# Two split buffers instead of three for the generated weights, and the factor split one conversion earlier

## The chip, the cores and the metric

The kernel runs on one core of one Trainium2 chip. The metric is the device time of one execution in microseconds (us), as the median of three runs: 1328.25 us before, 1326.74 to 1329.64.

## The reference

The inputs are x (16 x 512 x 512, float32) and a condition vector of 512 values for each of the 16 batches. Three things are computed one after the other:

```
c   = layernorm(cond) * gamma + beta
h   = gelu(c @ W1 + bias1)                   # 16 x 512
w   = h @ W2 + bias2                         # 16 x 16384: W2 is 512 x 16384, 32 MB
a1, b1, a2, b2 = split(w, 4), each 16 x 512 x 8
u   = einsum(btd,bdr->btr, x, a2)
mid = gelu(x @ base_down + einsum(btr,blr->btl, u, b2))
v   = einsum(blr,btl->btr, b1, mid)
L0  = x + mid @ base_up.T + einsum(bkr,btr->btk, a1, v)
x1  = x + L0
h_t = tanh(x1_t @ Wx + b + h_(t-1) @ Wh)     # 512 steps, h_0 = cond
out = x1 + hs
```

The low-rank factors a1, b1, a2, b2 of each batch thus have to be generated from W2 before x1 can be computed.

## The kernel before

**The stages.** The program has a start, a stage that generates the factors, a short ramp, and the recurrence of 512 steps, beside which the dense products of the next chunk of 32 steps run. The change lies in the stage that generates the factors.

**The factor stage.** W2 is read in 32 pieces of 512 of its 16384 columns, called halves here, n = 0 to 31 (`HALVES`). Two halves, 2m and 2m + 1, make tile m, of which there are 16 (`W2_TILES`, `LAST` = 15). A half is 1024 KB and lands in a ring of four places (`work`, `RING` = 4). `load(e)` on SyncE's queue (SP) starts the transfer of half n as entry e = n + 2, once the low conversion of half n - 4 has read the place (`w2_lo`). So that TensorE works with the precision needed, a half is held as a high part and a low part in a split buffer `w2_s[n % 3]`, whose memory is that of three tensors which are needed only later: `act_s`, `mid_s`, `wx_s`. The steps for a half are

- the high copy, `w2_high(n)` on ScalarE (ACT, line 434): it needs the half in the ring and, from n = 3 on, that TensorE has used the buffer's former high part (`row_hi`) and that VectorE has made its former low part (`w2_lo`), both for half n - 3;
- the low conversion, `w2_low(n)` on VectorE (DVE, line 608), raw minus high, which needs the high copy and the former low part used (`row_mm`);
- on TensorE (PE, line 835) four row multiplications with the high part and four with the low part, which end in `row_hi` and `row_mm`;
- the row copy on ScalarE (line 473) from PSUM to `wrow`, which ends in `row_done`.

The steps for a tile m are `spread(m)` on TensorE (line 822), `factor(m)` on VectorE (the sum of line 625 and the bias adds of line 631), `turn(m)` on TensorE (line 810) for tiles 4 to 7 and 12 to 15, the high copy of the factor, `factor_high(m)` on ScalarE (line 463), and its low part, `split_factor(m)` on VectorE (line 638). For the tiles with a turn these two are 128x256 (wide), for the others 128x128 (narrow).

**The order.** Each engine works through its own list, written out in the code, and stops at a wait until the semaphore is there. ScalarE's list for step n of its loop is: high copy of half n + 2; for odd n from 5 on `factor_high(n//2 - 2)`; row copy of half n. So `factor_high` stands behind the high copy of a later half. VectorE's list for step n is: low conversion of half n; for even n from 6 on `split_factor(n//2 - 3)`; for even n from 4 on `factor(n//2 - 2)`. TensorE's list for step n is: high row multiplications, low ones, a spread at odd n, a turn at even n.

**The transfers of x.** SyncE's list has the 16 transfers of chunk 0 of x (line 304) behind the load of half 25 and ahead of that of half 26. The loads of Wx and Wh come after half 31.

**After the stage.** VectorE transposes x (line 661), and the last two factors, 14 and 15, are made among the first dense work.

Of the kernel before, what the change touches and what calls it, by code (L numbers as in the profile page):

```python
# [5 lines left out]
P = 128  # L6
# [4 lines left out]
ALU = mybir.AluOpType  # L11
# [3 lines left out]
RANK = 8  # L15
# [8 lines left out]
GROUPS = 2  # L24
REPS = 2
HI, LO = 0, 1
# [64 lines left out]
def build(nc: bass.Bass, x, cond, down, up, gamma, beta, w1, bias1, w2, bias2, wx, wh, b, y):  # L91
# [6 lines left out]
    GB = B // GROUPS  # L98
# [6 lines left out]
    with ExitStack() as ctx:  # L105
        def sb(name, shape, dt=F32):
            return ctx.enter_context(nc.sbuf_tensor(name, shape, dt))
# [4 lines left out]
        def sem(name):  # L112
            return ctx.enter_context(nc.semaphore(name))
# [4 lines left out]
        wx_s = sb("wx_s", [P, 2, KT, D], F32R)  # L118
# [19 lines left out]
        act_s = sb("act_s", [P, 2, KT, COLS], F32R)  # L138
        mid_s = sb("mid_s", [P, 2, KT, COLS], F32R)
# [21 lines left out]
        w_scale, fwd, inv = scl[:, 0:1], scl[:, 1:2], scl[:, 2:3]  # L161
        bs = sb("bs", [P, KT])

        w2_s = (act_s, mid_s, wx_s)
        w1_f = work[:, RING, :].rearrange("p (k n) -> p k n", k=KT)

        wrow = wh_s[0:2 * B].rearrange("b s k n -> b (s k n)").bitcast(F32).rearrange("b (s n) -> b s n", s=2)
# [8 lines left out]
        bias2T = sb("bias2T", [P, 4, KT, RANK])  # L176
# [40 lines left out]
        w2_hi = sem("w2_hi")  # L217
        w2_lo = sem("w2_lo")
        row_hi = sem("row_hi")
        row_mm = sem("row_mm")  # L220
# [38 lines left out]
        LAST = len(W2_TILES) - 1  # L259
# [6 lines left out]
        def arrived(eng, e):  # L266

            eng.wait_ge(ring_in[e % RING], 16 * (e // RING + 1))

        def w2_raw(n):  # L270

            return work[:, (W2_ENTRY + n) % RING, :]
# [9 lines left out]
        def factor_views(n):  # L282

            q, dt = W2_TILES[n]
            if q in (1, 2):
                return (fac[:, n % 2, :, 0].rearrange("p g b r -> p g (b r)"),
                        (b1_s if q == 1 else a2_s)[:, dt].rearrange("p g (s n) -> p s g n", s=2))
            return (turned(n).rearrange("p (g n) -> p g n", g=GROUPS),
                    (a1_s if q == 0 else b2_s)[:, :, :, dt * P:(dt + 1) * P])
# [131 lines left out]
        def _(act):  # L421
# [6 lines left out]
            def w2_high(n):  # L428

                arrived(act, W2_ENTRY + n)  # L430
                if n >= 3:
                    act.wait_ge(row_hi, n - 2)
                    act.wait_ge(w2_lo, n - 2)
                nc.scalar.copy(w2_s[n % 3][:, HI].rearrange("p k n -> p (k n)"), w2_raw(n)).then_inc(w2_hi, 1)

            w2_high(0)

            act.wait_ge(hT_mm, 1)
            act.wait_ge(vT_done, 1)
            for m in range(KT):  # L440
                h1 = bulk[:, 1, m * B:(m + 1) * B]
                nc.scalar.activation(hT[:, m, :], h1, ACT.Gelu, bias=vT[:, 2, m:m + 1])
                last = nc.scalar.activation(h_s[:, m, HI, :], h1, ACT.Gelu, bias=vT[:, 2, m:m + 1])
# [7 lines left out]
            up_high(0)  # L451
            up_high(1)
            w2_high(1)
            up_high(2)
            up_high(3)
# [9 lines left out]
            for n in range(HALVES):  # L465
                if n + 2 < HALVES:
                    w2_high(n + 2)
                if n >= 5 and n % 2:
                    factor_high(n // 2 - 2)
                act.wait_ge(row_mm, n + 1)  # L470
                if n >= 4:
                    act.wait_ge(fac_mm, n // 2 - 1)
                nc.scalar.copy(wrow[:, n // 2 % 2, n % 2 * 512:n % 2 * 512 + 512],
                               bulk[0:2 * B, BANK_ROW + n % 2, :]).then_inc(row_done, 1)
# [76 lines left out]
        def _(dve):  # L551
# [29 lines left out]
            for k in range(KT):  # L581
                last = nc.vector.tensor_scalar(cT[:, k, :], bulk[:, 0, k * B:(k + 1) * B], vT[:, 0, k:k + 1],
                                               vT[:, 1, k:k + 1], ALU.mult, ALU.add)
# [13 lines left out]
            for g in range(GROUPS):  # L597
                last = nc.vector.tensor_copy(mv[:, g], mask_i[0:P // 2, :].rearrange("p (b o) -> p b o", o=1)
                                             .broadcast_to([P // 2, GB, TC]))
            link(last)  # L600

            def w2_low(n):

                dve.wait_ge(w2_hi, n + 1)
                if n >= 3:
                    dve.wait_ge(row_mm, n - 2)
                dst = w2_s[n % 3].rearrange("p s k n -> p s (k n)")
                nc.vector.tensor_tensor(dst[:, LO], w2_raw(n), dst[:, HI].bitcast(F32),  # L608
                                        ALU.subtract).then_inc(w2_lo, 1)

# [7 lines left out]
            def factor(n):  # L618

                q, dt = W2_TILES[n]  # L620
                f = fac[:, n % 2]
                dve.wait_ge(fac_mm, n + 1)
                if n >= 2:
                    dve.wait_ge(fac_split, n - 1)
                nc.vector.tensor_reduce(fsum[:], rec[:, n % 2, 0:RANK * 2 * B].rearrange(
                    "p (r s b) -> p r b s", r=RANK, s=2), AX.X, ALU.add).then_inc(fsum_done, 1)
                dve.wait_ge(fsum_done, n + 1)
                pw = fsum[:].rearrange("p r (g b) -> p g b r", g=GROUPS)
                bias = bias2T[:, q, dt:dt + 1, :].rearrange("p (o a) r -> p o a r", o=1).broadcast_to([P, GROUPS, GB, RANK])
                for rep in range(REPS):  # L630
                    last = nc.vector.tensor_tensor(f[:, :, rep], pw, bias, ALU.add)
                last.then_inc(fac_done, 1)

            def split_factor(n):

                src, dst = factor_views(n)
                dve.wait_ge(fac_hi, n + 1)
                nc.vector.tensor_tensor(dst[:, LO], src, dst[:, HI].bitcast(F32), ALU.subtract).then_inc(fac_split, 1)

            w2_low(0)  # L640
            dve.wait_ge(hT_done, 1)
            nc.vector.tensor_tensor(h_s[:, :, LO, :], hT[:], h_s[:, :, HI, :].bitcast(F32),
# [6 lines left out]
            split_up(3)  # L649
            for n in range(2, HALVES):  # L650
                w2_low(n)
                if n >= 6 and n % 2 == 0:
                    split_factor(n // 2 - 3)
                if n >= 4 and n % 2 == 0:
                    factor(n // 2 - 2)
            split_factor(LAST - 2)

            def turn_x(n, k):

# [120 lines left out]
        def _(pe):  # L780
# [6 lines left out]
            for k in range(KT):  # L787
                last = nc.tensor.transpose(bulk[:, 0, (KT + k) * B:(KT + k + 1) * B], cn[:, 0, k * P:(k + 1) * P],
                                           ident[0:B, 0:B])
# [3 lines left out]
            for m in range(KT):  # L793
                for k in range(KT):
                    last = nc.tensor.matmul(bulk[:, 1, m * B:(m + 1) * B], w1_f[:, k, m * P:(m + 1) * P], cT[:, k, :],
                                            start=(k == 0), stop=(k == KT - 1))
# [3 lines left out]
            for k in range(KT):  # L800
                for n in range(KT):
                    last = nc.tensor.transpose(bulk[:, BANK_UP[k], n * P:(n + 1) * P],
                                               up_f[:, n, k * P:(k + 1) * P], ident[:])
                last.then_inc(up_tr, 1)

            def turn(n):

                pe.wait_ge(fac_done, n + 1)
                for g in range(GROUPS):
                    last = nc.tensor.transpose(turned(n)[:, g * P:(g + 1) * P],  # L810
                                               fac[:, n % 2, g].rearrange("p e b r -> p (e b r)"), ident[:])
                last.then_inc(fac_tr, 1)

            def spread(n):


                pe.wait_ge(row_done, 2 * n + 2)
                if n >= 2:
                    pe.wait_ge(fac_split, n - 1)
                wv = wrow[:, n % 2, :].rearrange("b (d r) -> b d r", r=RANK)  # L820
                for r in range(RANK):
                    last = nc.tensor.transpose(rec[:, n % 2, r * 2 * B:(r + 1) * 2 * B], wv[:, :, r],
                                               ident[0:2 * B, 0:2 * B])
                last.then_inc(fac_mm, 1)

            pe.wait_ge(h_split, 1)
            for n in range(HALVES):
                for part, ready, done in ((HI, w2_hi, row_hi), (LO, w2_lo, row_mm)):
                    pe.wait_ge(ready, n + 1)
                    if part == HI and n < 2:  # L830
                        pe.wait_ge(up_split, n + 1)
                    elif part == HI:
                        pe.wait_ge(row_done, n - 1)
                    for k in range(KT):
                        last = nc.tensor.matmul(bulk[0:2 * B, BANK_ROW + n % 2, :], h_s[:, k].rearrange("p s b -> p (s b)"),
                                                w2_s[n % 3][:, part, k, :], start=(part == HI and k == 0),
                                                stop=(part == LO and k == KT - 1))
                    last.then_inc(done, 1)
                if n >= 3 and n % 2:
                    spread(n // 2 - 1)  # L840
                if n >= 4 and n % 2 == 0 and W2_TILES[n // 2 - 2][0] in (0, 3):
                    turn(n // 2 - 2)
# [141 lines left out]
```

## Time and profile before

| | before |
|---|---|
| median of 3 runs | 1328.25 us |
| the profiled execution's own time | 1328.25 us |
| its span | 1326.5 us |
| TensorE busy, matmul | 1260.3 us (95%) |
| VectorE busy | 981.9 us (74%) |
| ScalarE busy | 702.6 us (53%) |
| granted TensorE clock, mean | 0.978 |
| packets of the kernel's DMA queue q1 | 72.49 MB, 24.2% of 16 engines' span |

The span is the time between the first and the last instruction that the profile shows; the execution's own time is 1.75 us longer. Busy shares are means over all stages. The page also cuts the span into 40 slices of 33 us; in the DMA line the first four read 8998, and from the sixth on it is mostly 1 or 2, so the stage in the first 135 us is the one in which the transfers matter.

### The profile page before, as it was taken

The page shows a single profiled execution, that of the slowest core. Times are in us where ns is not written, and L with a number is a line of the kernel's source. Part 1 is how long each engine was busy: PE and PEld are TensorE (multiplying, and loading weights), DVE is VectorE, ACT ScalarE, POOL GpSimd, SP SyncE. Part 2 cuts the span into 40 slices and gives each one's busy share as a digit, 9 for nine tenths or more (in the row PEclk, how much of TensorE's full clock was granted, in tenths as well). Part 3 has the DMA queues.
Part 4 walks back from the last instruction along what each step waited for, and adds up shares of the span by engine and source line. Part 5 has one row for each costly group of instructions (what it writes and reads, how often), then busy time and mean ns, then how long its engine had stood idle before and what let it go on. Part 6 is the DMA issues. An engine that isn't in the chain of part 4 may idle for free.

```text
span 1326.5 us, 49268 instructions
## 1 busy us (share of the span) xinstructions
PE 1260.3 (95%) x20268; PEld 1015.6 (77%) x20268; DVE 981.9 (74%) x3723; ACT 702.6 (53%) x2499; POOL 266.5 (20%) x525
## 2 busy tenths in 40 slices
PE   6886989999999999999999999999999999999995
PEld 4443768888888888888888888888888888888764
DVE  5895557777777878787878787777778787877564
ACT  5775325555555555555555555555555555545442
POOL 1000102222222222222222122222222222222111
PEclk8897989999999999999999999999999999999998
DMA  8998210121221112121312121212211121102021
GB/s 294 327 308 275 46 21 10 27 41 28 35 34 27 29 31 35 28 41 18 50 18 47 23 42 27 40 28 34 34 27 29 32 34 26 27 2 34 2 35 33
DMA packets 292271, 75.63 MB, mean 57 GB/s; under 512 B 273072, under 2 KB 273088, under 8 KB 292048
## 3 DMA queue, kind: packets, MB, share of 16 engines
q1 hardware_dynamic: 292048, 72.49, 24.2%
q8 instruction: 160, 2.62, 0.9%
q14 instruction: 63, 0.52, 0.2%
HBM read 55.68 MB, written 16.78 MB: 55 GB/s over the span
## 4 chain that ended last, share of the span: by engine, by line
PE 76%; DVE 9%; ACT 7%; DMA 4%; issue 2%; SPq 2%; POOL 0%; DVEq 0%; POOLq 0%; ACTq 0%
PE bulk L861 39%; PE rec L882 29%; PE bulk L850 4%; PE bulk L864 4%; DMA work<-in_L_cond_W_dram 4%; ACT hf L529 3%; DVE z L724 2%; DVE act_s L699 2%; ACT rec L481 1%; SPq L304 1%; DVE act_s L608 1%; DVE work L694 1%; ACT act_s L508 1%; ACT both L496 1%; DVE mid_s L608 1%
## 5 line engine op out<-in xcount | busy, mean ns | idle before, releaser
L882 PEld LDWEIGHTS rec<-hs,wh_s 128*128 128x128 f16 x16352 | 442.8, 96 | 141.7 <-DVE hs L732 138.1
L529 ACT ACTIVATE hf<-z,scl 128x32 f32<-128x32 f32 x1024 | 273.8, 315 | 500.4 <-DVE z L724 496.1
L882 PE MATMUL rec<-hs,wh_s 128*128 128x32 f16 x16352 | 493.2, 177 | 13.0 <-ACT rec L481 10.6
L417 POOL TENSOR_TENSOR work<-work,hf 128x64 f32<-128x64 f32 x512 | 255.6, 499 | 909.1 <-DVE hs L732 909.1
L724 DVE TENSOR_REDUCE z<-rec 128x32 f32<-128x96 f32 x1024 | 229.8, 255 | 124.2 <-PE rec L882 105.0
L729 DVE TENSOR_SCALAR hs<-hf 128x32 f16<-128x32 f32 x1024 | 181.4, 177 | 106.6 <-ACT hf L529 106.6
L732 DVE SCALAR_TENSOR_TENSOR hs<-hf,hs 128x32 f16<-128x32 f32 x1024 | 196.8, 192 | 35.3
L861 PE MATMUL bulk<-mid_s,up_s 128*128 128x512 f32 x768 | 218.2, 407 | 0.0
L861 PE MATMUL bulk<-act_x,down_s 128*128 128x512 f32 x768 | 217.9, 407 | 0.0
L861 PE MATMUL bulk<-act_s,wx_s 128*128 128x512 f32 x768 | 206.5, 406 | 0.0
L481 ACT ACTIVATE rec<-work 128x32 f32<-128x32 f32 x1024 | 183.9, 210 | 0.0
L861 PEld LDWEIGHTS bulk<-act_s,wx_s 128*128 128x128 f32 x768 | 135.4, 189 | 22.2
L861 PEld LDWEIGHTS bulk<-act_x,down_s 128*128 128x128 f32 x768 | 132.4, 189 | 17.7
L861 PEld LDWEIGHTS bulk<-mid_s,up_s 128*128 128x128 f32 x768 | 132.1, 189 | 17.4
L513 ACT ACTIVATE work<-bulk,bs,scl 128x512 f32<-128x512 f32 x64 | 48.0, 776 | 22.8 <-PE bulk L861 22.4
L699 DVE TENSOR_TENSOR act_s<-work,act_s 128x512 fp32r<-128x512 f32 x64 | 44.2, 690 | 14.2 <-ACT act_s L508 14.2
L690 DVE TENSOR_TENSOR mid_s<-gel,mid_s 128x512 fp32r<-128x512 f32 x64 | 44.5, 695 | 7.8 <-ACT mid_s L503 7.8
L694 DVE SCALAR_TENSOR_TENSOR work<-work,bulk 128x512 f32<-128x512 f32 x64 | 43.6, 681 | 7.6 <-PE bulk L864 6.2
L508 ACT CAST act_s<-work 128x512 fp32r<-128x512 f32 x64 | 38.7, 604 | 14.8 <-DVE work L694 14.8
L864 PE MATMUL bulk<-rank_s,a_s 128*128 128x256 f32 x256 | 46.1, 293 | 0.0
L502 ACT ACTIVATE gel<-bulk 128x512 f32<-128x512 f32 x64 | 37.9, 593 | 14.8 <-PE bulk L864 12.3
L864 PE MATMUL bulk<-rank_s,b_s 128*128 128x256 f32 x256 | 45.7, 291 | 0.0
(118 smaller groups left out, 974.1 us busy)
## 6 DMA issues: line engine op xcount, KB each, us to landing
work<-in_L_cond_W_dram SPq DMA_DIRECT2D x33, 1024.0 KB, 7.6
work<-in_x_dram SPq DMA_DIRECT2D x256, 64.0 KB, 3.5
out_dram<-work SPq DMA_DIRECT2D x256, 64.0 KB, 2.4
work<-in_L_cond_base_up_dram SPq DMA_DIRECT2D x1, 1024.0 KB, 5.9
work<-in_L_cond_base_down_dram SPq DMA_DIRECT2D x1, 1024.0 KB, 7.7
work<-in_L_cond_Wx_dram SPq DMA_DIRECT2D x1, 1024.0 KB, 6.8
work<-in_L_cond_Wh_dram SPq DMA_DIRECT2D x1, 1024.0 KB, 5.9
bias2T<-in_L_cond_bias_dram SPq DMA_DIRECT2D x4, 16.0 KB, 3.5
```

Of the source, the lines that this page charges most:

```text
L417: nc.gpsimd.tensor_tensor(xs, xs, hf[:, t % 4], ALU.add).then_inc(sum_done, 1)
L481: nc.scalar.activation(R[f][:, :, PARTS, :], xw[:, c % 2].rearrange("p k (b t) -> p k b t", t=TC)[:, f * HT:(f + 1) * HT, :, t], ACT.Copy) ...
L529: nc.scalar.activation(hf[:, t % 4, half], z[:, half], ACT.Tanh, scale=inv).then_inc(tanh_done, 1)
L694: nc.vector.scalar_tensor_tensor(out=x1[n % 3][:, m], in0=x1[n % 3][:, m], scalar=2.0, in1=bulk[:, BANK_OUT[m], :], op0=ALU.mult, op1=ALU. ...
L699: nc.vector.tensor_tensor(act_s[:, LO, m], x1[n % 3][:, m], act_s[:, HI, m].bitcast(F32), ALU.subtract).then_inc(x1lo_done, 1)
L724: nc.vector.tensor_reduce(z[:, f * HT:(f + 1) * HT], R[f].rearrange("p m j b -> p m b j"), AX.X, ALU.add).then_inc(z_done, 1)
L729: nc.vector.tensor_scalar(hs[:, half, 0, :], hf[:, t % 4, half], H_SCALE, None, ALU.mult).then_inc(hi_done, 1)
L732: nc.vector.scalar_tensor_tensor(out=hs[:, half, 1, :], in0=hf[:, t % 4, half], scalar=H_SCALE, in1=hs[:, half, 0, :], op0=ALU.mult, op1=A ...
L850: last = nc.tensor.matmul(bulk[:, out_bank, g * GC:(g + 1) * GC], fac_s[:, k, g, :], src[:, a, k, g * GC:(g + 1) * GC], start=(k == g == a ...
L861: mm = nc.tensor.matmul(bulk[:, banks[m], :], w_s[:, w, k, m * P:(m + 1) * P], src[:, a, k, :], start=(i in starts), stop=(i in ends), ski ...
L864: mm = nc.tensor.matmul(bulk[:, banks[m], k * GC:(k + 1) * GC], rank_f[:, -1 - p, k, m * P:(m + 1) * P], rank_s[:, k * GC:(k + 1) * GC], s ...
L882: last = nc.tensor.matmul(R[fo][:, m, 0:PARTS, :], wh_s[:, q, k, n * P:(n + 1) * P], hs[:, k, :, :], start=(m == k == q == 0), stop=(k == ...
```

## The change

The split buffers of the halves become two, `act_s` and `mid_s`, and every wait that guards one goes from "three halves ago" to "two halves ago". `split_factor` of tile m is put behind the low conversion of half 2m + 5 rather than of 2m + 6. The bias adds of `factor` are written as four operations of 64 elements rather than two of 128. (The old call of `split_factor(LAST - 2)` after the loop becomes the one in its last step.)

```diff
-        w2_s = (act_s, mid_s, wx_s)
+        w2_s = (act_s, mid_s)
...
                 arrived(act, W2_ENTRY + n)
-                if n >= 3:
-                    act.wait_ge(row_hi, n - 2)
-                    act.wait_ge(w2_lo, n - 2)
-                nc.scalar.copy(w2_s[n % 3][:, HI].rearrange("p k n -> p (k n)"), w2_raw(n)).then_inc(w2_hi, 1)
+                if n >= 2:
+                    act.wait_ge(row_hi, n - 1)
+                    act.wait_ge(w2_lo, n - 1)
+                nc.scalar.copy(w2_s[n % 2][:, HI].rearrange("p k n -> p (k n)"), w2_raw(n)).then_inc(w2_hi, 1)
...
                 dve.wait_ge(w2_hi, n + 1)
-                if n >= 3:
-                    dve.wait_ge(row_mm, n - 2)
-                dst = w2_s[n % 3].rearrange("p s k n -> p s (k n)")
+                if n >= 2:
+                    dve.wait_ge(row_mm, n - 1)
+                dst = w2_s[n % 2].rearrange("p s k n -> p s (k n)")
...
-                bias = bias2T[:, q, dt:dt + 1, :].rearrange("p (o a) r -> p o a r", o=1).broadcast_to([P, GROUPS, GB, RANK])
+                bias = bias2T[:, q, dt:dt + 1, :].broadcast_to([P, GB, RANK])
                 for rep in range(REPS):
-                    last = nc.vector.tensor_tensor(f[:, :, rep], pw, bias, ALU.add)
+                    for g in range(GROUPS):
+                        last = nc.vector.tensor_tensor(f[:, g, rep], pw[:, g], bias, ALU.add)
...
             for n in range(2, HALVES):
                 w2_low(n)
-                if n >= 6 and n % 2 == 0:
-                    split_factor(n // 2 - 3)
                 if n >= 4 and n % 2 == 0:
                     factor(n // 2 - 2)
-            split_factor(LAST - 2)
+                if n >= 5 and n % 2:
+                    split_factor(n // 2 - 2)
```

On VectorE before, from the low conversion of half 5 (into `wx_s`) to that of half 7 (into `mid_s`); `a_s` is the split factor, `fac` the factor:

```order
L608 TENSOR_TENSOR wx_s<-work,wx_s 128x2048 [waits row_mm,w2_hi]
L608 TENSOR_TENSOR act_s<-work,act_s 128x2048 [waits row_mm,w2_hi]
L638 TENSOR_TENSOR a_s<-fac,a_s 128x2x64 [waits fac_hi]
L625 TENSOR_REDUCE fsum<-rec 128x128 [waits fac_mm]
L631 TENSOR_TENSOR fac<-fsum,bias2T 128x2x64 [waits fsum_done]
L631 TENSOR_TENSOR fac<-fsum,bias2T 128x2x64
L608 TENSOR_TENSOR mid_s<-work,mid_s 128x2048 [waits row_mm,w2_hi]
```

The same piece of VectorE's list now, half 5 in `mid_s`, half 6 in `act_s`, half 7 in `mid_s`:

```order
L608 TENSOR_TENSOR mid_s<-work,mid_s 128x2048 [waits row_mm,w2_hi]
L639 TENSOR_TENSOR a_s<-fac,a_s 128x2x64 [waits fac_hi]
L608 TENSOR_TENSOR act_s<-work,act_s 128x2048 [waits row_mm,w2_hi]
L625 TENSOR_REDUCE fsum<-rec 128x128 [waits fac_mm]
L632 TENSOR_TENSOR fac<-fsum,bias2T 128x64 [waits fsum_done]
L632 TENSOR_TENSOR fac<-fsum,bias2T 128x64 x3
L608 TENSOR_TENSOR mid_s<-work,mid_s 128x2048 [waits row_mm,w2_hi]
```

The split with its wait for `fac_hi` has moved from behind the low conversion of half 6 to ahead of it, and two bias adds have become four.

On ScalarE before, steps 4 and 5 of its loop, with the high copies of halves 6 and 7:

```order
L434 CAST act_s<-work 128x2048 [waits w2_lo,row_hi,ring_in0]
L473 COPY wh_s<-bulk 32x512 [waits fac_mm,row_mm]
L434 CAST mid_s<-work 128x2048 [waits w2_lo,row_hi,ring_in1]
L463 CAST a_s<-fac 128x2x64 [waits fac_done]
L473 COPY wh_s<-bulk 32x512 [waits fac_mm,row_mm]
L434 CAST wx_s<-work 128x2048 [waits w2_lo,row_hi,ring_in2]
```

The same steps now:

```order
L434 CAST act_s<-work 128x2048 [waits w2_lo,row_hi,ring_in0]
L473 COPY wh_s<-bulk 32x512 [waits fac_mm,row_mm]
L434 CAST mid_s<-work 128x2048 [waits w2_lo,row_hi,ring_in1]
L463 CAST a_s<-fac 128x2x64 [waits fac_done]
L473 COPY wh_s<-bulk 32x512 [waits fac_mm,row_mm]
L434 CAST act_s<-work 128x2048 [waits w2_lo,row_hi,ring_in2]
```

Nothing has moved on ScalarE; the names of the waits are the same and their counts are one higher: the copy of half 7 waited for the low conversion of half 4 and now waits for that of half 5. The factor's high copy (L463) still stands behind it.

## Rows read from the trace of the kernel before

**Rows 1.** The page: the chain of work that ended last, by engine.

```profile
PE 76%; DVE 9%; ACT 7%; DMA 4%; issue 2%; SPq 2%; POOL 0%; DVEq 0%; POOLq 0%; ACTq 0%
```

**Rows 2.** Windows: length, PE, PEld, DVE, ACT, POOL busy, PE clock, DMA share, GB/s.

```profile
60.00:70.00 10.00, 8.99 (x47) 4.90 (x46) 9.22 (x12) 8.20 (x9) 0.00 (x0) 1.00 0.95 320
```

**Rows 3.** Timeline, ACT and DVE, 59.9 to 67.9: start, length, instruction.

```profile
59.99 1.90 ACT L434 CAST mid_s<-work 128x2048 fp32r<-128x2048 f32 x1 [1.56 <-DMA work<-in_L_cond_W_dram]
...
61.80 0.29 ACT L463 CAST a_s<-fac 128x128 fp32r<-128x128 f32 x1
...
62.12 0.29 DVE L638 TENSOR_TENSOR a_s<-fac,a_s 128x128 fp32r<-128x128 f32 x1 [0.71 <-ACT a_s L463]
62.33 0.42 DVE L625 TENSOR_REDUCE fsum<-rec 128x128 f32<-128x256 f32 x1
...
62.79 0.67 DVE L631 TENSOR_TENSOR fac<-fsum,bias2T 128x128 f32<-128x128 f32 x2
63.37 2.29 DVE L608 TENSOR_TENSOR mid_s<-work,mid_s 128x2048 fp32r<-128x2048 f32 x1
...
65.56 2.29 DVE L608 TENSOR_TENSOR wx_s<-work,wx_s 128x2048 fp32r<-128x2048 f32 x1
```

**Rows 4.** Timeline, ACT and DVE, one wide tile near 81.

```profile
80.61 0.36 ACT L463 CAST b_s<-rec 128x256 fp32r<-128x256 f32 x1
...
81.01 0.42 DVE L638 TENSOR_TENSOR b_s<-rec,b_s 128x256 fp32r<-128x256 f32 x1
...
81.35 0.41 DVE L625 TENSOR_REDUCE fsum<-rec 128x128 f32<-128x256 f32 x1
```

**Rows 5.** Timeline, conversions of halves 5, 7 (high copy), 21 and 31.

```profile
36.60 2.28 DVE L608 TENSOR_TENSOR wx_s<-work,wx_s 128x2048 fp32r<-128x2048 f32 x1
...
40.56 1.91 ACT L434 CAST mid_s<-work 128x2048 fp32r<-128x2048 f32 x1 [0.33 <-DMA work<-in_L_cond_W_dram]
...
88.99 2.28 DVE L608 TENSOR_TENSOR act_s<-work,act_s 128x2048 fp32r<-128x2048 f32 x1
...
131.60 2.27 DVE L608 TENSOR_TENSOR mid_s<-work,mid_s 128x2048 fp32r<-128x2048 f32 x1
```

**Rows 6.** Page, DMA issues: half loads, KB, us to landing.

```profile
work<-in_L_cond_W_dram SPq DMA_DIRECT2D x33, 1024.0 KB, 7.6
```

**Rows 7.** Timeline, SyncE's issues of x and the ScalarE copies after them.

```profile
91.71 14.45 SPq L304 DMA_DIRECT2D work<-in_x_dram  x16
...
106.20 16.67 SPq L358 DMA_DIRECT2D work<-in_L_cond_W_dram  x6
...
114.12 1.90 ACT L434 CAST wx_s<-work 128x2048 fp32r<-128x2048 f32 x1 [12.40 <-DMA work<-in_L_cond_W_dram]
...
116.83 1.91 ACT L434 CAST act_s<-work 128x2048 fp32r<-128x2048 f32 x1 [0.33 <-DMA work<-in_L_cond_W_dram]
...
134.85 10.12 SPq L304 DMA_DIRECT2D work<-in_x_dram  x16
```

**Rows 8.** Lines by form, VectorE: an operation of 128x64.

```profile
L642 DVE TENSOR_TENSOR h_s<-hT,h_s 128x64 fp32r<-128x64 f32 x1 | 0.2, 211 | 0.0
```

**Rows 9.** Chain of waits in order of time: bias adds after the stage.

```profile
137.55 0.64 DVE fac L631 x2
```

**Rows 10.** Timeline, TensorE's row multiplications; idle time before in brackets.

```profile
23.78 3.59 PE L835 MATMUL bulk<-act_s,h_s 128*32 128x512 f32 x8 [4.04 <-DVE up_s L615]
...
38.94 1.12 PE L835 MATMUL bulk<-wx_s,h_s 128*32 128x512 f32 x4 [0.95 <-DVE wx_s L608]
...
46.30 1.54 PE L835 MATMUL bulk<-mid_s,h_s 128*32 128x512 f32 x4 [1.91 <-DVE mid_s L608]
...
48.78 3.62 PE L835 MATMUL bulk<-wx_s,h_s 128*32 128x512 f32 x8
```

**Rows 11.** Waits, 20 to 150: total us, times, longest us.

```profile
DVE b_s L638 <- ACT b_s L463: 5.0, 5, 1.5
...
DVE a_s L638 <- ACT a_s L463: 2.0, 3, 0.7
```

More of the change, by code:

```diff
@@ L835, in _ @@
                         last = nc.tensor.matmul(bulk[0:2 * B, BANK_ROW + n % 2, :], h_s[:, k].rearrange("p s b -> p (s b)"),
-                                                w2_s[n % 3][:, part, k, :], start=(part == HI and k == 0),
+                                                w2_s[n % 2][:, part, k, :], start=(part == HI and k == 0),
                                                 stop=(part == LO and k == KT - 1))
```

## The prediction

> **What bounds the kernel now.** I read the chain of waits first. Its shares by engine show TensorE with 76% and the transfers with 4% [rows 1]: most of the span is the recurrence, which the change doesn't touch, so all depends on when the factor stage ends. The windows then show that stage: between 60 and 70 us the DMA engines are busy at 0.95 and VectorE at 9.22 of 10 us, ScalarE at 8.20 [rows 2]. The reader is to see two things close to their limit, the transfers ahead. The timeline gives the rhythm. The low conversion of half 5 begins at 36.60 and that of half 21 at 88.99 [rows 5]: 52.39 us for 8 pairs of halves, 6.55 us for a pair, 2 MB. VectorE needs less for a pair: from its split at 62.12 on it works without a gap to the end of the second low conversion at 65.56 + 2.29 [rows 3], 5.73 us. So the pair is paced by the ring's transfers, and VectorE has some 0.8 us to spare. After the stage TensorE takes over without a pause worth the name, so I let a delay of the stage's last low conversion (it ends at 131.60 + 2.27 = 133.87 [rows 5]) reach the end in full: the ramp's loads of Wx and Wh and its x transfers hang on the same conversions and move with it.
>
> **The two waits together.** Taken alone, each is harmless. Two buffers: the high copy of half n + 2 now waits for the low conversion of half n, and then takes 1.90 us on ScalarE, while VectorE has the low conversion of n + 1 (2.19 us from start to next start [rows 3]) to do; that would hide it. The earlier split: before, it had a whole low conversion between it and its high copy, and even so VectorE waited for it at times (5.0 and 2.0 us in all [rows 11]). Together they make a line that nothing runs beside: the low conversion of an odd half n ends; only then the high copy of n + 2 may start; `factor_high` is queued behind that copy; VectorE stands at the split, which waits for `factor_high`; and the low conversion of n + 1, whose data has long been there, is queued behind the split. TensorE and the ring wait for that low conversion in turn.
>
> **One pair, step by step.** From the end of the low conversion of an odd half n to that of n + 2: semaphore to the next engine 0.06 (the low conversion of half 5 ends at 38.88 [rows 5], TensorE starts at 38.94 [rows 10]); high copy's start to `factor_high`'s start 1.81 (59.99 to 61.80); to the split 0.32; to the next VectorE instruction 0.21; low conversion to the next instruction 2.19; sum to first bias add 0.46; two bias adds 0.58 (62.79 to 63.37); low conversion 2.29 (all [rows 3]); and two more bias adds, 0.26, priced below. Sum 7.92 + 0.26 = 8.18 us. For a wide tile the copy to the split is 0.40 and the split to the next 0.34 [rows 4], 0.21 more: 8.39. Other things that could end later: the transfer of half n + 2 is issued when the low conversion of n - 2 ends, one pair earlier, and lands 7.6 us after issue [rows 6], so it is there just in time, and with the pairs longer than 6.55 us the queue ahead of it gets shorter.
>
> **The bias adds.** Two of 128 elements take 0.58 us, 0.29 each. The nearest row of 64 elements is 0.211 us long where the split of 128 is 0.29 [rows 8, 3]: 0.08 less for 64 elements less. So four of 64 take 4 x 0.21 = 0.84, 0.26 more. Bounds: 4 x 0.13 = 0.52, if they follow each other 0.08 closer than the row's length as the long adds do (0.67 - 0.29 = 0.38 long, 0.29 apart), that is 0.06 less than before; and 4 x 0.29 = 1.16, 0.58 more, if size doesn't count. I take 0.26, nearest to the row. It is on the line in each pair, and covered before by VectorE's 0.8 us to spare.
>
> The Trainium skill (Perfetto Trace Analysis, Optimizing Scalar/DVE Operations) counts about 60 ns of engine time for each VectorE operation on SBUF beside its elements, and half of a profiled length as overlapped with the next; by it two more operations with the same elements would cost an estimated 0.12 us a factor, 0.14 less than my price, some 2 us less over the stage. The spacing of 0.29 in the trace for 128 elements is longer than that page would make it, so I stay with the rows.
>
> **The start.** Up to half 5 nothing is late: transfers set the pace and the first split stands behind it. `factor(0)` costs 0.26 more, so the low conversion of half 5 ends at 39.14. The high copy of half 7 starts when its transfer lands, 40.56 [rows 5]; from there the pair runs as above without its 0.06: half 7 ends at 40.56 + 8.12 = 48.68. Three narrow pairs (to half 13) and four wide ones (to half 21) follow: 48.68 + 3 x 8.18 + 4 x 8.39 = 106.78. Before it was 88.99 + 2.28 = 91.27. That is 15.5 us late.
>
> **The gap at the x transfers.** Before, SyncE issues x at 91.71, 0.44 after that conversion, and is at it for 14.49 us until 106.20; half 26 is there at 114.12, 7.92 later, half 27 at 116.83, 2.71 later [rows 7]. ScalarE stands 12.40 us idle in front of it. One would expect this gap to swallow part of the delay. It doesn't, since SyncE reaches the x transfers only when the low conversion of half 21 is done: the gap moves along. Within it VectorE has halves 22 to 25 to do, which take 2 x 8.2 = 16.4 us instead of some 14, still less than 14.49 + 7.92. At its end a new wait comes in: the split is now ahead of the low conversion of half 26, and its high copy is behind the high copy of half 27. So, with X for the x issues: 106.78 + 0.44 + X + 7.92 + 2.71, then 1.81 + 0.32 + 0.21 to the low conversion of half 26, 2.19 + 0.46 + 0.84 to that of 27, 2.29 to its end. For X the trace has 14.49 here, with three halves under way, and 10.12 for the 16 of the next chunk [rows 7]. There will be fewer halves under way, so I take 12.5. Half 27 ends at 138.47. Then one narrow and one wide pair: 138.47 + 8.18 + 8.39 = 155.04. Against 133.87 that is 21.2 us.
>
> **After the stage.** Factors 14 and 15 are on the path (the two adds of one are a piece of 0.64 us of the chain [rows 9]): 2 x 0.26 = 0.5.
>
> **TensorE's clock.** The row multiplications of a part take 1.12 us for four at the high clock (2.4 GHz) [rows 10], but 3.59 for eight at the low one (1.2 GHz). After 1.91 us without work at 46.30 the clock falls, and the eight at 48.78 take 3.62 [rows 10]. In the new pair TensorE waits twice for about 1.3 us. At the high clock it keeps up: the high part of n + 2 is used about 1 us before the low conversion of n + 2 ends, 0.5 us for tiles with a turn. At the low clock it ends 0.4 us after it, or 0.8 with a turn, and holds the next high copy up by so much. With 6 narrow and 5 wide pairs that is between 0 and 6.4 us; some stretches at low clock being likely, I add 2.
>
> **Sum.** 21.2 + 0.5 + 2 = 23.7. The profiled execution took 1328.25 us (span 1326.5 and 1.75 around it), which is also the median shown. 1328.25 + 23.7 = 1352.
>
> **The rivals.**
> 1. TensorE becomes the bound at half clock. For it: its waits get longer, and eight multiplications at 0.45 us with a spread fill 8.6 us a pair, more than 8.18. Against: a TensorE that is always at work has got its high clock back each time in the trace. Price: 6.4 instead of 2, so 1356 to 1357. The Trainium skill (TensorE: Matmul & The Clock Gate, What's actually happening) has the low clock as the default and activity as what releases it; a stage with a third of idle time speaks for this rival, and the window at 1.00 in rows 2 was one with 8.99 of 10 us busy.
> 2. Nothing changes: `factor_high` is done by the time VectorE gets to the split, and the pairs stay at the 6.55 us of the transfers: 1328 to 1329. For it: ScalarE is the less busy engine and VectorE has 0.8 us to spare. Against: the wait's count and ScalarE's order leave no way for it.
> 3. Faster. The pairs stay at 6.55, and the split made earlier ends the 7.0 us of waits at it [rows 11]; that is worth nothing at the transfers' pace, but the x issues run with less beside them and take 10.12 instead of 14.49, and the load of half 26 goes out 4.4 us earlier: 1324. It decides if the pair stays below 6.55 + 4.4/8 = 7.1 us. Against it is the same as against rival 2.
>
> **How the numbers follow.** Forecast 0.82, rival 1 0.12, rival 2 0.03, rival 3 0.03. The forecast's own bounds: X between 10.12 and 14.49 gives -2.4 to +2; bias adds between -0.06 and 0.58 in 13 places on the path give -4.2 to +4.2; the clock -2 to +4.4. They seldom fall together: 1345 to 1360, which takes in rival 1. What a measurement can tell from no change is about 0.2%, 2.7 us. Slower 0.95, same 0.02, faster 0.03.
>
> **What would show it.** In the timeline after: VectorE idle some 2.3 us in each pair just ahead of L639, ended by ScalarE's L463 (in sum about 13 x 2.3 = 30 us of waits), and then a low conversion without a wait; the high copy starting 0.06 us after an odd low conversion ends; the DMA share near 0.95 x 6.55/8.2 = 0.76; last low conversion ending near 155; bias adds 0.21 us apart. The forecast is wrong if pairs are at 6.5 to 7 us (rivals 2 and 3), if the high copy is started by TensorE's row multiplications (rival 1), or if the stage ends 20 us later and the recurrence begins at the old time.

## The result and the profile after

The changed kernel takes 1350.32 us (median of 4 runs, 1348.88 to 1352.69) against 1328.95 us of the kernel before in the same runs. The ratio is 1.0166, with a 95% interval of 1.0143 to 1.0187: 21 us slower. The profiled execution was the slowest of the changed kernel's, 1356.64 us with a span of 1354.9, so its trace shows some 6 us more than a typical run; where that matters it is said.

The page, its first two sections and the chain of work that ended last, by engine (the longer form of [rows 1]):

```profile
PE 1273.1 (94%) x20268; PEld 1019.6 (75%) x20268; DVE 983.7 (73%) x3755; ACT 702.6 (52%) x2499; POOL 266.6 (20%) x525
...
DVE  5665754778787878777777778787878787877564
...
DMA  8777611113121212121212212111222121202021
...
PE 76%; DVE 9%; ACT 7%; issue 3%; DMA 3%; SPq 1%; POOL 0%; DVEq 0%; POOLq 0%; ACTq 0%
```

VectorE does the same work as before (983.7 us against 981.9), in a longer stage. The stretch of high transfer shares is now five slices long, at 8 down to 6, where it was four at 8 and 9.

The timeline shows why. VectorE's part, from the low conversion of half 11 to that of half 13; start, length, instruction, in brackets the idle time ahead and what ended it:

```profile
65.75 2.29 DVE L608 TENSOR_TENSOR mid_s<-work,mid_s 128x2048 fp32r<-128x2048 f32 x1
70.28 0.29 DVE L639 TENSOR_TENSOR a_s<-fac,a_s 128x128 fp32r<-128x128 f32 x1 [2.24 <-ACT a_s L463]
70.49 2.29 DVE L608 TENSOR_TENSOR act_s<-work,act_s 128x2048 fp32r<-128x2048 f32 x1
72.69 0.42 DVE L625 TENSOR_REDUCE fsum<-rec 128x128 f32<-128x256 f32 x1
73.15 0.78 DVE L632 TENSOR_TENSOR fac<-fsum,bias2T 128x64 f32<-128x64 f32 x4
73.84 2.29 DVE L608 TENSOR_TENSOR mid_s<-work,mid_s 128x2048 fp32r<-128x2048 f32 x1
```

ScalarE's part of the same time, with the high copies of halves 13, 14 and 15:

```profile
68.15 1.90 ACT L434 CAST mid_s<-work 128x2048 fp32r<-128x2048 f32 x1 [0.98 <-DVE mid_s L608]
69.96 0.29 ACT L463 CAST a_s<-fac 128x128 fp32r<-128x128 f32 x1
...
72.89 1.90 ACT L434 CAST act_s<-work 128x2048 fp32r<-128x2048 f32 x1 [2.16 <-DVE act_s L608]
...
76.96 1.91 ACT L434 CAST mid_s<-work 128x2048 fp32r<-128x2048 f32 x1 [1.60 <-PE bulk L835]
```

The reader is to see one line that changes engine and never overlaps. The low conversion of half 11 ends at 65.75 + 2.29 = 68.04. At 68.15 ScalarE starts the high copy of half 13. The factor's high copy follows at 69.96. VectorE has stood idle for 2.24 us and starts the split at 70.28, and only then the low conversion of half 12, whose high copy had been done since 66.70. In [rows 3] the same split had another conversion between it and its source, and 0.71 us of idle time.

The waits between 20 and 180 us (engine, line and what it waited for; total us, times, longest):

```profile
DVE b_s L639 <- ACT b_s L463: 27.7, 8, 10.2
ACT act_s L434 <- DVE act_s L608: 24.6, 11, 2.5
...
ACT act_s L434 <- DMA work<-in_L_cond_W_dram: 17.4, 4, 10.7
DVE a_s L639 <- ACT a_s L463: 16.2, 6, 5.8
...
ACT mid_s L434 <- PE bulk L835: 7.5, 6, 1.6
```

The first and the fourth answer to [rows 11]: VectorE waits 43.9 us at the split, where it waited 7.0. Of these, 5.8 are ahead of the first split and 10.2 at the gap of the x transfers; in the other 11 pairs the wait is 2.24 to 3.04 us. From the high copy of half 8 on ScalarE waits for transfers only at that gap.

### The profile page after: what moved, and what is told of

It reads as the page before. It is cut to its first block, busy times and chain, and to the rows that moved or that the text cites. A ratio compares the mean times of both kernels' runs of the same rounds, so it can differ in the third digit from the quotient of the medians.

```text
span 1354.9 us, 49302 instructions
## 1 busy us (share of the span) xinstructions
PE 1273.1 (94%) x20268; PEld 1019.6 (75%) x20268; DVE 983.7 (73%) x3755; ACT 702.6 (52%) x2499; POOL 266.6 (20%) x525
## 4 chain that ended last, share of the span: by engine, by line
PE 76%; DVE 9%; ACT 7%; issue 3%; DMA 3%; SPq 1%; POOL 0%; DVEq 0%; POOLq 0%; ACTq 0%
PE bulk L861 38%; PE rec L882 28%; PE bulk L850 4%; PE bulk L864 4%; ACT hf L529 3%; DMA work<-in_L_cond_W_dram 2%; DVE act_s L608 2%; PE bulk L835 2%; DVE act_s L699 2%; DVE z L724 2%; ACT rec L481 1%; DVE mid_s L608 1%; SPq L304 1%; DVE work L694 1%; ACT act_s L508 1%
## 5 line engine op out<-in xcount | busy, mean ns | idle before, releaser
L835 PE MATMUL bulk<-act_s,h_s 128*32 128x512 f32 x128 | 44.0, 480 | 33.8 <-DVE act_s L608 23.1
L835 PEld LDWEIGHTS bulk<-act_s,h_s 128*32 128x32 f32 x128 | 13.5, 124 | 54.7 <-DVE act_s L608 31.3
L434 ACT CAST act_s<-work 128x2048 fp32r<-128x2048 f32 x16 | 30.5, 1904 | 42.8 <-DVE act_s L608 24.6
L835 PE MATMUL bulk<-mid_s,h_s 128*32 128x512 f32 x128 | 43.8, 485 | 8.1 <-DVE mid_s L608 8.1
```

## The experiments

All compare with the kernel before, timed in the same rounds.

**Two buffers alone.** The first half of the change; the split and the adds stay.

```diff
-        w2_s = (act_s, mid_s, wx_s)
+        w2_s = (act_s, mid_s)
...
-                if n >= 3:
-                    act.wait_ge(row_hi, n - 2)
-                    act.wait_ge(w2_lo, n - 2)
+                if n >= 2:
+                    act.wait_ge(row_hi, n - 1)
+                    act.wait_ge(w2_lo, n - 1)
...
```

(VectorE's wait and the three places with `n % 3` are changed as in the whole change.)

> The kernel before with the two split buffers and their waits alone; the split of a tile stays behind the low conversion of half 2m+6, the bias adds stay two. Theory of the prediction (the line needs both waits together): the high copy of half n+2 starts after the low conversion of an odd half n and runs beside that of n+1, so the split finds its high copy done; pairs stay at 6.5 to 6.7 us, 1328 to 1331 us. Rival (the buffer count is what costs): pairs at 8 us or more, 1345 or more.

Measured: 1329.36 us, ratio 1.0004 (0.9995 to 1.0013). Its VectorE timeline, low conversions of halves 15 and 16 and of 17 and 18:

```profile
69.67 2.28 DVE L608 TENSOR_TENSOR mid_s<-work,mid_s 128x2048 fp32r<-128x2048 f32 x1
71.87 2.28 DVE L608 TENSOR_TENSOR act_s<-work,act_s 128x2048 fp32r<-128x2048 f32 x1
76.04 2.29 DVE L608 TENSOR_TENSOR mid_s<-work,mid_s 128x2048 fp32r<-128x2048 f32 x1
78.24 2.29 DVE L608 TENSOR_TENSOR act_s<-work,act_s 128x2048 fp32r<-128x2048 f32 x1
```

Two conversions stand back to back, 2.20 apart, and this pair (69.67 to 76.04) is 6.37 us; over the 8 pairs from half 5 to half 21 (36.80 to 89.14) it is 6.54, where it was 6.55 before. One pair earlier a high copy can be seen that had to wait for a low conversion, that of half 13:

```profile
63.71 2.28 DVE L608 TENSOR_TENSOR mid_s<-work,mid_s 128x2048 fp32r<-128x2048 f32 x1
65.91 2.28 DVE L608 TENSOR_TENSOR act_s<-work,act_s 128x2048 fp32r<-128x2048 f32 x1
...
66.11 1.90 ACT L434 CAST mid_s<-work 128x2048 fp32r<-128x2048 f32 x1 [0.20 <-DVE mid_s L608]
```

It runs beside the low conversion of half 14, as the prediction had it. The third buffer was worth nothing that these runs can tell.

**The earlier split alone.**

```diff
             for n in range(2, HALVES):
                 w2_low(n)
-                if n >= 6 and n % 2 == 0:
-                    split_factor(n // 2 - 3)
                 if n >= 4 and n % 2 == 0:
                     factor(n // 2 - 2)
-            split_factor(LAST - 2)
+                if n >= 5 and n % 2:
+                    split_factor(n // 2 - 2)
```

> The kernel before with the earlier split alone; three split buffers, two bias adds. Theory of the prediction (harmless when alone): 1328 to 1330. Rival, worked out after the trace of the changed kernel was seen: the split still waits for a high copy of the factor queued behind the high copy of half n+2, which now starts when its transfer lands (a). From there 7.9 us to the end of the low conversion of n+2; the transfer of n+6 is issued then and lands some 6.5 to 7.6 later, so two pairs take 14.4 to 15.5 us, 0.7 to 1.2 us a pair more than before over 11 pairs, and at the gap the split waits behind the copy of half 27, 2 to 3 us more: 1336 to 1344, near 1339.

Measured: 1336.76 us, ratio 1.0066 (1.0047 to 1.0086), 7 to 9 us slower. So the theory that either edit is harmless alone fell for this one. The rival's range holds; its middle, 1339, was too high. Its low conversions of halves 5, 21, 27 and 31:

```profile
36.72 2.28 DVE L608 TENSOR_TENSOR wx_s<-work,wx_s 128x2048 fp32r<-128x2048 f32 x1
...
93.64 2.28 DVE L608 TENSOR_TENSOR act_s<-work,act_s 128x2048 fp32r<-128x2048 f32 x1
...
127.01 2.28 DVE L608 TENSOR_TENSOR act_s<-work,act_s 128x2048 fp32r<-128x2048 f32 x1
...
140.61 2.29 DVE L608 TENSOR_TENSOR mid_s<-work,mid_s 128x2048 fp32r<-128x2048 f32 x1
```

From half 5 to 21 it is 56.92 us, 7.1 a pair where it was 6.55 [rows 5], so 4.5 us in all by then; the last conversion starts at 140.61 instead of 131.60, 9.0 later in all. With three buffers the high copy of half n + 2 starts when its transfer lands, often before the low conversion of n ends, and the split's wait is shorter than with two, but it is there: between 55 and 105 us it is 0.65 to 1.96 us in each pair.

**Four bias adds alone.**

```diff
-                    last = nc.vector.tensor_tensor(f[:, :, rep], pw, bias, ALU.add)
+                    for g in range(GROUPS):
+                        last = nc.vector.tensor_tensor(f[:, g, rep], pw[:, g], bias, ALU.add)
```

> The kernel before with four bias adds of 64 elements instead of two of 128, nothing else. Both theories: hidden in each pair behind the transfers, 2 x 0.1 to 0.26 us for factors 14 and 15: 1328 to 1329. If VectorE and not the transfers set the pace before, 16 x 0.12 = 2 us more: 1330 to 1331.

Measured: 1330.62 us, ratio 1.0013 (1.0000 to 1.0026). It is at most some 3.5 us and may be nothing; the interval doesn't tell the two expectations apart.

**Both waits with two bias adds.** The changed kernel with the lines of the diff above taken back.

> The changed kernel with its two bias adds of 128 elements as before: both waits, not the adds. In the trace of the changed kernel the four adds take 0.70 us from the first to the next low conversion against 0.58, so they are worth 13 x 0.12 = 1.6 us on the line: 1348 to 1350, against 1350.3. By the price of the prediction (0.26) it would be 3.4 us: 1347. If the shape of the adds were a cause of its own, 1340 or less.

Measured: 1349.50 us, ratio 1.0164 (1.0143 to 1.0185) against 1.0166 for the whole change. The adds are worth between nothing and a few us; all the rest is the two waits. Buffers alone cost nothing that can be told, the earlier split alone 0.66%, both 1.64%: together they cost more than their sum, as the line says.

**The factor's high copy ahead.** The changed kernel, with one exchange on ScalarE.

```diff
             for n in range(HALVES):
+                if n >= 5 and n % 2:
+                    factor_high(n // 2 - 2)
                 if n + 2 < HALVES:
                     w2_high(n + 2)
-                if n >= 5 and n % 2:
-                    factor_high(n // 2 - 2)
```

> The changed kernel with one exchange on ScalarE: in each odd step the high copy of the factor stands ahead of the high copy of half n+2, not behind it. Theory (the line is high copy, then factor's high copy, then split): the split no longer waits for the 1.9 us copy, pairs fall back to the pace of the transfers, 6.5 to 6.7 us: 1329 to 1333 us. Rival (the pair is long because two buffers tie the conversions, or because TensorE is at half clock): 1345 or more.

Measured: 1329.77 us, ratio 1.0004 (0.9992 to 1.0015). Two buffers, the earlier split and four adds are all still there, and the whole loss is gone. This is the run that settles the cause: it is the place of the 0.29 us factor copy behind the 1.90 us copy of a half. It rules out that two buffers tie the conversions in themselves. TensorE's clock it doesn't rule out, since that rose with the exchange. Against the clock stands a pair of the changed kernel, from half 23 to 25 (length; busy PE, PEld, DVE, ACT, POOL; TensorE clock; DMA share; GB/s):

```profile
118.59:126.67 8.08, 5.20 (x24) 2.46 (x24) 5.80 (x9) 2.58 (x3) 0.00 (x0) 1.00 0.53 82
```

At a granted clock of 1.00 and with the transfers at half of their time it still takes 8.08 us, not 6.55. The windows of 20 us of the run with the exchange (same columns):

```profile
40.00:60.00 20.00, 15.63 (x76) 7.68 (x74) 18.56 (x26) 16.00 (x19) 0.00 (x0) 1.00 0.98 332
60.00:80.00 20.00, 17.53 (x89) 9.28 (x90) 18.31 (x25) 16.86 (x16) 0.00 (x0) 1.00 1.00 341
```

The transfers are the bound again, at a share of 0.98 to 1.00; VectorE is busy for 18.3 to 18.6 of 20 us.

**The same with three buffers and two adds.**

> Three split buffers, two bias adds, the earlier split, and the factor's high copy ahead of the copy of half n+2. If the 7 us that the earlier split costs alone are its wait for the queued high copy, they go: 1327 to 1330. If they come from where VectorE's split stands by itself: 1335 or more.

Measured: 1327.76 us, ratio 0.9986 (0.9977 to 0.9995). The 7 us of the earlier split are gone, and it is a little faster than before, 0.14%, with an interval that ends just short of no change.

**The x transfers spread.** The kernel before, with the 16 transfers of x behind 16 loads instead of in one block.

```diff
-            for e in range(HALVES - RING):
-                load(e)
-            sp.wait_ge(hT_mm, 1)
-            for k in range(KT):
-                dma_x(sp, 0, k)
-            for e in range(HALVES - RING, WH_ENTRY + 1):
-                load(e)
+            for e in range(WH_ENTRY + 1):
+                load(e)
+                if e == 9:
+                    sp.wait_ge(hT_mm, 1)
+                if 10 <= e < 26:
+                    k, i = divmod(e - 10, P // SQ)
+                    sp.dma_start(xn[i * SQ:(i + 1) * SQ, :, k, :], rows(x, 0, k)[i]).then_inc(x_in[k], 16)
```

> The kernel before with the 16 transfers of x of chunk 0 issued one behind each of 16 loads (entries 10 to 25) instead of in one block of 14.5 us behind the load of half 25. If the gap costs because SyncE's queue holds the next half back: the idle 12.4 us on ScalarE at the gap goes, the x data costs the transfer engines some 6 to 9 us spread over the stage; 3 to 6 us faster, 1323 to 1326. If the x transfers cost the stage as much wherever they stand: 1328 to 1331.

Measured: 1323.04 us, ratio 0.9950 (0.9936 to 0.9965). Its windows (columns as above) and its last low conversion:

```profile
60.00:80.00 20.00, 17.13 (x72) 8.49 (x72) 16.28 (x17) 14.17 (x16) 0.00 (x0) 0.83 1.03 321
80.00:100.00 20.00, 14.60 (x71) 7.37 (x71) 16.44 (x16) 14.09 (x13) 0.00 (x0) 0.99 1.00 313
100.00:120.00 20.00, 18.27 (x83) 9.01 (x81) 18.89 (x23) 16.65 (x19) 0.00 (x0) 0.93 1.00 344
...
125.39 2.28 DVE L608 TENSOR_TENSOR mid_s<-work,mid_s 128x2048 fp32r<-128x2048 f32 x1
```

The last one starts 6.2 us earlier than at 131.60 [rows 5], and the kernel is 6.4 us faster: the gap of 12.4 us [rows 7] is gone, and about half of it comes back. That it comes back as the time of the x data, in a stage whose DMA share is 1.00 to 1.03, is the likely reading; no run separates it.

**The same in the changed kernel.**

> The changed kernel with the same spreading of the x transfers. Here pairs of 8.2 us leave the transfer engines idle for a fifth of the time, so the x data is covered and the gap goes whole: in the trace of the changed kernel halves 22 to 27 take 32.2 us, three pairs are 24.6 to 25: 7 us less, 1343 us (1341 to 1346). If pairs were paced by transfers after all, 1348 or more.

Measured: 1343.23 us, ratio 1.0100 (1.0087 to 1.0114), 7 to 9 us less than the changed kernel, as worked out: with longer pairs the x data has room beside the halves. In its trace the low conversions of halves 22 to 27 take 24.8 us (107.59 to 132.41) against 32.2. The gap had been carried along by the change and had swallowed nothing: with it, these halves take 31.2 us in the kernel before (91.27 to 122.47).

**The two gains together.** Earlier split, factor's high copy ahead, x spread, three buffers, two adds.

> Three split buffers, two bias adds, the earlier split with the factor's high copy ahead of the copy of half n+2, and the x transfers spread over 16 loads. If the gains of the two edits (ratios 0.9986 and 0.9950 alone) stem from different places they add up: 1321.0 to 1321.5 us. If both only take slack that the transfers' pace then takes back, it is the x spread alone: 1322.8.

Measured: 1319.54 us, ratio 0.9930 (0.9916 to 0.9944): 9 us faster than the kernel before and 31 faster than the changed one. It is a little under the product of the two ratios (0.9936), within the interval: the gains add up.

## Why the prediction came out right

1352 us was forecast and 1350.3 measured, within a range of 1345 to 1360. The mechanism was right but for one step, and that the number came so close is in part luck: the profiled execution alone, whose terms can be read, was 28.4 us slower than before and not 23.7, and the four timed ones 21.4. Point by point:

- **What bounds the stage, and that its delay reaches the end.** Right, to within some 3 us. By the traces the x spread moved the stage's end by 6.2 us and the span by 5.3 (1321.2 against 1326.5), the earlier split alone 9.0 and 8.9 (1335.4), and both waits with two adds 23.7 (the last low conversion ends at 157.55) and 21.2 (1347.7).
- **The line of two waits.** Right, and shown by the exchange on ScalarE, which takes the whole loss away.
- **"Taken alone, each is harmless."** This step failed for the earlier split. It alone costs 7 to 9 us, since its high copy is queued behind the next half's copy even when that starts at the transfer's pace. For the two buffers it held (1.0004). The sum didn't rest on the step, since it went by both waits together.
- **The pair.** Forecast 8.18 us narrow and 8.39 wide. The trace has 68.04 to 73.84 + 2.29 = 76.13, which is 8.09, and for the wide one the two rows below: 8.29 from one end to the next.

```profile
82.86 2.28 DVE L608 TENSOR_TENSOR mid_s<-work,mid_s 128x2048 fp32r<-128x2048 f32 x1
...
91.16 2.27 DVE L608 TENSOR_TENSOR mid_s<-work,mid_s 128x2048 fp32r<-128x2048 f32 x1
```

  Two terms of it were off and leave 0.10 a pair: the step to ScalarE is 0.11 (68.04 to 68.15), not 0.06, and four adds take 0.69 (73.15 to 73.84), not 0.84. Single adds are 0.26 us long and about 0.17 apart. The extra cost is 0.11 a factor, not 0.26. The Trainium skill (Perfetto Trace Analysis, Optimizing Scalar/DVE Operations), with its 60 ns for each operation, had led to an estimate of 0.12, and the trace agrees with that. The row of 64 elements that I went by was no guide to the spacing of operations that follow each other.
- **The gap.** 12.5 us was taken for the x issues; SyncE's timeline has 13.63, and ScalarE's first copy after it comes 7.44 after the next load's issue, not 7.92:

```profile
110.92 13.63 SPq L304 DMA_DIRECT2D work<-in_x_dram  x16
124.59 18.51 SPq L358 DMA_DIRECT2D work<-in_L_cond_W_dram  x6
```
```profile
132.03 1.90 ACT L434 CAST act_s<-work 128x2048 fp32r<-128x2048 f32 x1 [10.74 <-DMA work<-in_L_cond_W_dram]
...
134.74 1.90 ACT L434 CAST mid_s<-work 128x2048 fp32r<-128x2048 f32 x1 [0.34 <-DMA work<-in_L_cond_W_dram]
```

  Halves 22 to 27 take 32.2 us (110.47 to 142.71), where 31.7 were forecast. X itself was 13.67 with the step to the next load, inside the bounds of 10.12 and 14.49. The new wait at its end is there: VectorE's split of that place waits 10.20 us.
- **TensorE's clock.** 2 us were put down. In 11 pairs the high copy starts 0.11 to 0.83 us after the low conversion's end; what is over 0.11 sums to 2.1 us, and nearly all of it is in five pairs in which TensorE ran at the low clock: 0.23 to 0.30 in narrow ones, 0.47 and 0.72 in wide ones, where the prediction had 0.4 and 0.8. One is the high copy at 76.96 above, which waited for the first four, the high part, of these eight multiplications:

```profile
74.82 3.00 PE L835 MATMUL bulk<-mid_s,h_s 128*32 128x512 f32 x8
```

  Rival 1 thus came in part: the sign named for it, a high copy started by TensorE's row multiplications, is there in 6 of the 11 pairs, but it cost 2.1 us and not 6.4. Its 8.6 us for the work of a pair at the low clock was too high, too: sixteen multiplications at 0.45 and a spread of 1.06 are 8.3. The granted clock was 0.63 to 0.68 in three of the five windows of 10 us from 40 to 90 us, and 1.00 in the other two. TensorE's rows of the changed kernel show one rise and one fall:

```profile
49.45 3.61 PE L835 MATMUL bulk<-mid_s,h_s 128*32 128x512 f32 x8
...
53.99 1.11 PE L835 MATMUL bulk<-act_s,h_s 128*32 128x512 f32 x4
56.42 1.91 PE L835 MATMUL bulk<-act_s,h_s 128*32 128x512 f32 x4 [1.32 <-DVE act_s L608]
...
64.74 1.12 PE L835 MATMUL bulk<-act_s,h_s 128*32 128x512 f32 x4 [1.81 <-DVE act_s L608]
```

  The Trainium skill (TensorE: Matmul & The Clock Gate, What's actually happening) has activity as what releases the low clock. The rise agrees with it: eight multiplications at the low clock (3.61 us) and a spread follow each other without idle time, and the next four take 1.11. What makes the clock fall isn't sorted by the length of the idle stretch alone: after 1.32 us of it the four multiplications take 1.91 us, and after 1.81 us of it they take 1.12.
- **The DMA share.** 0.76 was forecast for the stage; from 40 to 110 us it was 0.75.
- **Rivals 2 and 3.** Neither came. The cheaper block of x transfers that rival 3 hoped for didn't come either: it took 13.63 us, not 10.12. The 6.4 us that the x transfers were worth needed the block taken apart.

The profiled execution is 28.4 us longer in span, not 21.4. Of that, 25.5 is the last low conversion's end (159.37 against 133.87): the start was 2.5 us later than forecast, as the high copy of half 7 began at 43.06 and not at 40.56, behind the transfer of half 6, for which ScalarE waited 3.64 us. The rest, 2.9 us, lies behind the stage, where the ramp alone is 3.6 us longer.

## What to carry to other kernels

A wait costs what stands in front of the thing waited for in the other engine's list, not what the thing itself takes: 0.29 us of work behind a 1.90 us copy made 2.2 us of idle time in each pair. When a buffer is taken away or a consumer is moved earlier, write down the line of engines that the new waits join, and look whether any step in it is a short one queued behind a long one; exchanging the two cost nothing here (ratio 1.0004). A stage paced by transfers hides such waits only up to its spare time, and a block of other transfers in its queue can hold up what stands behind it (6.4 us here).

## What the runs showed of the hardware that I had not expected

The ramp after the stage isn't of one length. From the end of the last low conversion to the first multiplication of the recurrence it takes 59.3 us in the kernel before (133.87 to 193.14) and 62.9 in the profiled execution of the changed one (159.37 to 222.26), with the same instructions but for the bias adds; in the changed kernel with x spread it is 57.2 (148.79 to 206.01), and in the other eight traces 57.3 to 60.0. The granted clock differs in these stretches. Windows of 5 us of the kernel before (columns as above, the clock is the third number from the end):

```profile
140.00:145.00 5.00, 4.55 (x22) 3.78 (x22) 3.01 (x7) 2.01 (x3) 0.00 (x0) 0.76 0.63 98
145.00:150.00 5.00, 5.00 (x26) 4.20 (x25) 1.29 (x4) 1.83 (x3) 4.17 (x1) 1.00 0.29 46
```

And the same work in the changed kernel:

```profile
165.00:170.00 5.00, 4.43 (x20) 3.97 (x21) 3.06 (x9) 0.95 (x2) 0.00 (x0) 0.56 0.67 104
170.00:175.00 5.00, 5.00 (x19) 4.01 (x18) 2.87 (x5) 2.17 (x2) 1.58 (x1) 0.76 0.29 46
```

TensorE is as busy, but the high clock comes back some 5 us later in this execution. The next stretch at the low clock is longer in it as well: between 205 and 210 us the clock is 0.51, where it is 1.00 at the same place of the kernel before, 180 to 185. That this is why the profiled run is above the median is likely and wasn't tested. It also sets what a comparison of single executions is worth here: 3 us either way from the ramp alone.
